# Block-sparse preparation: powers and scores as row tiles, scores in the score ring, another order of pieces

### What does this kernel compute?

```python
x = x + _L0_attn_a_ref(_layernorm(x, axis=-1), ...)
...
x = x + _L1_attn_a_ref(_layernorm(x, axis=-1), ...)      # the block-sparse stage
...
def _L1_attn_a_ref(hidden_states, ...):
    ...
    q = proj(Wq, bq)
    k = proj(Wk, bk)
    v = proj(Wv, bv)
    gates = jax.nn.sigmoid(hidden_states @ Wg + bg)
    ck = k.reshape(B, nh, nblocks, BLOCK, hd).mean(axis=3)
    cv = v.reshape(B, nh, nblocks, BLOCK, hd).mean(axis=3)
    compressed_out = _attn(q, ck, cv)
    scale = 1.0 / jnp.sqrt(jnp.asarray(hd, q.dtype))
    imp = jnp.einsum('bhqd,bhkd->bhqk', q, ck) * scale
    block_scores = jax.nn.softmax(imp, axis=-1).sum(axis=2)
    _, idx = jax.lax.top_k(block_scores, TOPK)
    ...
    selected_out = _attn(q, sel_k, sel_v)
    ...
    sliding_out = _attn(q, k, v, mask=wmask[None, None])
    out = g[..., 0:1] * compressed_out + g[..., 1:2] * selected_out + g[..., 2:3] * sliding_out
    out = out.transpose(0, 2, 1, 3).reshape(B, L, H)
    return out @ Wo + bo
```

### Which lines change?

The powers multiply 32 rows for each quad instead of 128, on four row groups of the array, one matmul after the other into four banks; the rows of peaks lie in the same row groups (`block_turn` writes 8 rows for each quad, 32 rows apart), and the second matmul of each quad takes 8 rows instead of 32. The block scores take 4 rows for each quad instead of 128. All four quads of a half are one piece now. The scores leave the key ring for the two double banks of the score ring, the key ring has its four banks from the beginning, and the spare matmuls between the first scores take a bank of the key ring ("heat"). The order in `attend_blocks` is another: the projections of q and k ahead of the first powers, `block_invert` of the first half ahead of the block peaks, `lay` behind the ranking.

```diff
-            for g in range(GROUPS):
-                yield "block_power", b, 0, g
-                if nxt:
-                    yield "qk", b + 1, g
-                if scored:
-                    yield "block_score", b - 1, 0, g
+            if nxt:
+                for i in range(4):
+                    yield "qk", b + 1, i
+            yield "block_power", b, 0
+            if scored:
+                yield "block_score", b - 1, 0
...
                 yield "v", b + 1, 0
                 yield "v", b + 1, 1
                 yield "table", b + 1
+            yield "block_power", b, 1
+            if nxt:
                 yield "means", b + 1
...
-            for g in range(GROUPS):
-                yield "block_power", b, 1, g
-                if nxt and g < 2:
-                    yield "lay", b + 1, g
             if scored:
-                for g in range(GROUPS):
-                    yield "block_score", b - 1, 1, g
+                yield "block_score", b - 1, 1
                 yield "sum_scores", b - 1
+            yield "block_invert", b, 0
             if nxt:
                 yield "block_peak", b + 1, 0
+                yield "block_peak", b + 1, 1
             if scored:
                 yield "lay_scores", b - 1
+                yield "rank", b - 1
             if nxt:
-                yield "block_peak", b + 1, 1
-            if scored:
-                yield "rank", b - 1
-            yield "block_invert", b, 0
+                for c in range(2):
+                    yield "lay", b + 1, c
             yield "block_out", b, 0
...
-            first = [piece for _ in range(units + lead) for piece in (*next_score(), ("warm", 2))]
+            first = [piece for n in range(units + lead) for piece in (*next_score(), ("heat", 2, n))]
             yield from among(first, [("block_keep", B - 1)], pick_blocks(B - 2))
-            yield "warm", 10
-            yield ("widen",)
+            yield "heat", 10, units + lead
...
-        key_ring, uses = Ring(banks(ps, 3, 4)), {}
+        key_ring, uses = Ring(banks(ps, 4, 4)), {}
...
-                 "block_power": (key_ring, "act", 1), ...
-                 "block_score": (key_ring, "dve", 1), ...
+                 "block_power": (key_ring, "act", GROUPS), ...
+                 "block_score": (score_ring, "dve", 2), ...
+                 "locate": (key_ring, "dve", 1), "heat": (key_ring, "pe", 1),
...
-                def block_power(b, half, g):
-                    use = one("block_power", b, half, g)
+                def block_power(b, half):
+                    mine = uses["block_power", b, half]
                     pe.wait_ge(*key_act.at(one("block_turn", b, half).over))
-                    wait_empty(pe, use, key_empty)
-                    pe.matmul(use.slot, mean_rows[:, b % 2, tile(g)], q_value[:, b % 2, columns(half)],
-                              start=True, stop=False)
-                    pe.matmul(use.slot, peak_spread[:, g, :], block_peak_rows[:, columns(half)], start=False,
-                              stop=True).then_inc(*key_full.one())
+                    for use in mine:
+                        wait_empty(pe, use, key_empty)
+                    for g, use in enumerate(mine):
+                        rows = of_head(g, 32)
+                        pe.matmul(use.slot, mean_rows[rows, b % 2, tile(g)], q_value[rows, b % 2, columns(half)],
+                                  start=True, stop=False)
+                    for g, use in enumerate(mine):
+                        rows = of_head(g, 2 * GROUP)
+                        pe.matmul(use.slot, peak_spread[rows, :], block_peak_rows[rows, columns(half)], start=False,
+                                  stop=True).then_inc(*key_full.one())
...
-                def score_of_blocks(b, half, g):
-                    use = one("block_score", b, half, g)
+                def score_of_blocks(b, half):
+                    mine = uses["block_score", b, half]
                     pe.wait_ge(*key_dve.at(one("block_invert", b, half).over))
-                    wait_empty(pe, use, key_empty)
-                    pe.matmul(use.slot, head_spread[:, g, :], block_inverse_rows[:, half, :],
-                              start=True, stop=True).then_inc(*key_full.one())
+                    for use in mine:
+                        wait_empty(pe, use, score_empty)
+                    for g in range(GROUPS):
+                        rows = of_head(g, GROUP)
+                        made = pe.matmul(mine[g // 2].slot[:, g % 2, :], head_spread[rows, :],
+                                         block_inverse_rows[rows, half, :], start=True, stop=True)
+                        if g % 2:
+                            made.then_inc(*score_full.one())
...
+                def dense(n, spare):
                     for _ in range(n):
-                        pe.matmul(spare, ident_bf[:], mask_q[:, 0].rearrange("p a k -> p (a k)"), start=True, stop=True)
+                        made = pe.matmul(spare, ident_bf[:], mask_q[:, 0].rearrange("p a k -> p (a k)"), start=True, stop=True)
+                    return made
+
+                def heat(n, turn):
+                    use = one("heat", n, turn)
+                    wait_empty(pe, use, key_empty)
+                    dense(n, use.slot).then_inc(*key_full.one())
```

More of the change, by code:

```diff
@@ L113, in __init__ @@
         self.before = [None] * len(slots)
-    def add(self, slot):
-        self.slots.append(slot)
-        self.before.append(None)
     def take(self, by):
@@ L135, in wait_empty @@
         by, count = use.earlier
-        pe.wait_ge(*empty[by].at(count))
+        if by != "pe":
+            pe.wait_ge(*empty[by].at(count))
 class Banks:
@@ L1930, in sparse_stage @@
         own = load("own", [P, HEADS])
-        peak_spread = load("peak_spread", [2 * HEADS, GROUPS, P], F16)
-        head_spread = load("head_spread", [P, GROUPS, P])
+        peak_spread = load("peak_spread", [P, P], F16)
+        head_spread = load("head_spread", [P, P])
         block_sum = load("block_sum", [P, 32])
@@ L1961, in sparse_stage @@
         block_peak_parts = sbuf("block_peak_parts", [P, TPB, HEADS, 2], F16)
-        block_peak_rows = sbuf("block_peak_rows", [2 * HEADS, T], F16)
+        block_peak_rows = sbuf("block_peak_rows", [P, T], F16)
         factor = sbuf("factor", [P, 3, BANK])
@@ L2094, in score_last_blocks @@
             for half in range(HALVES):
-                for g in range(GROUPS):
-                    yield [("block_score", b, half, g)]
+                yield [("block_score", b, half)]
+                yield from [[] for _ in range(GROUPS - 1)]
             yield [("sum_scores", b), ("lay_scores", b)]
@@ L2263, in sparse_stage @@
         for piece in schedule():
-            if piece[0] == "widen":
-                key_ring.add(ps[:, 7, :])
             if piece[0] == "divide" and piece[3]:
@@ L2365, in last_gates_in_ @@
                     else:
-                        sp.wait_ge(*key_full.at(one("block_power", B - 1, 1, GROUPS - 1).n))
+                        sp.wait_ge(*key_full.at(one("block_power", B - 1, 1).n))
                         sp.wait_ge(*gates_out.at(16))
@@ L2411, in spread @@
                     else:
-                        sp.wait_ge(*key_full.at(one("block_score", B - 1, HALVES - 1, GROUPS - 1).n))
+                        sp.wait_ge(*score_full.at(one("block_score", B - 1, HALVES - 1).n))
                         sp.wait_ge(*block_inverse_out.at(16 * GROUPS * B))
@@ L2575, in block_turn @@
                     for j in range(TPC):
-                        made = pe.matmul(use.slot[0:2 * HEADS, tile(j)], block_peak_parts[:, TPC * half + j].rearrange(
-                            "p h s -> p (h s)"), ident_half[:], start=True, stop=True)
+                        for g in range(GROUPS):
+                            heads = slice(GROUP * g, GROUP * (g + 1))
+                            made = pe.matmul(use.slot[of_head(g, 2 * GROUP), tile(j)],
+                                             block_peak_parts[:, TPC * half + j, heads].rearrange("p h s -> p (h s)"),
+                                             ident_half[:], start=True, stop=True)
                     made.then_inc(*key_full.one())
-                def block_power(b, half, g):
-                    use = one("block_power", b, half, g)
+                def block_power(b, half):
+                    mine = uses["block_power", b, half]
                     pe.wait_ge(*key_act.at(one("block_turn", b, half).over))
-                    wait_empty(pe, use, key_empty)
-                    pe.matmul(use.slot, mean_rows[:, b % 2, tile(g)], q_value[:, b % 2, columns(half)],
-                              start=True, stop=False)
-                    pe.matmul(use.slot, peak_spread[:, g, :], block_peak_rows[:, columns(half)], start=False,
-                              stop=True).then_inc(*key_full.one())
+                    for use in mine:
[8 more added lines that the diff above has]
```

(59 more changed lines are left out.)

8 lines of the change are left out of this document (4 added, 4 removed).

### What does the profiler show before the change?

The page is one execution under the profiler, slowest core; times in us unless marked ns, Lnnn a source line. Parts: engine busy times, 40 slices in busy tenths (PEclk is TensorE's granted clock), DMA queues, the critical chain, the costliest instruction groups (busy, mean ns, idle before and its releaser), DMA issues. The chain is left out here.

```text
span 3846.8 us, 92363 instructions
## 1 busy us (share of the span) xinstructions
PE 3196.8 (83%) x38488; PEld 1475.7 (38%) x38488; DVE 2798.6 (73%) x4270; ACT 2304.9 (60%) x3872; POOL 1268.2 (33%) x1048
## 2 busy tenths in 40 slices
PE   6999999899967777689979888888996676876799
PEld 2222222256521121146633233333455454654445
DVE  8898899587769999977756677766445667756743
ACT  3888888766554555456643287776655455543565
POOL 1101000045536687745544001121005564642100
PEclk7999999999967778789989799999997666655899
DMA  4101010000010001010026102211000000000100
GB/s 104 29 9 29 15 24 8 19 20 2 5 39 14 20 17 33 17 34 1 2 53 94 28 20 39 42 45 34 1 8 4 4 3 4 3 4 3 31 9 15
DMA packets 133701, 84.70 MB, mean 22 GB/s; under 512 B 89858, under 2 KB 104755, under 8 KB 133155
## 3 DMA queue, kind: packets, MB, share of 16 engines
q1 hardware_dynamic: 130598, 74.58, 8.9%
q0 software_dynamic: 2688, 4.20, 0.7%
HBM read 47.36 MB, written 18.01 MB: 17 GB/s over the span
## 5 line engine op out<-in xcount | busy, mean ns | idle before, releaser
L999 DVE TENSOR_REDUCE attn_peak_halves<-attn_ps 128x2 f32<-128x1024 f32 x512 | 601.5, 1219 | 56.1 <-PE attn_ps L830 48.4
L952 ACT ACTIVATE attn_weights<-attn_ps 128x512 f32<-128x512 f32 x1024 | 530.9, 602 | 99.0 <-PE attn_ps L858 99.0
L3863 POOL TENSOR_TENSOR delta_q<-delta_q,delta_weighted 128x512 f32<-128x512 f32 x240 | 324.5, 1378 | 258.1 <-ACT delta_weighted L4267 257.9
L1260 POOL TENSOR_TENSOR moe_hidden<-moe_exact,moe_hidden 128x512 f16<-128x512 f32 x256 | 296.8, 1163 | 332.2 <-ACT moe_hidden L1244 323.7
L3045 DVE TENSOR_REDUCE sparse_peak<-sparse_ps 128x4 f32<-128x1024 f32 x256 | 299.0, 1218 | 108.9 <-PE sparse_ps L2672 108.8
L254 PE MATMUL moe_ps<-moe_xT_halves,moe_w_halves 128*128 128x512 f16 x1536 | 364.0, 384 | 9.4 <-DVE moe_w_halves L1277 5.9
L1795 POOL TENSOR_TENSOR mamba_out_c<-mamba_states,mamba_c_rep 128x1024 f32<-128x1024 f32 x128 | 301.4, 2365 | 170.0 <-DVE mamba_states L1862 131.4
L858 PE MATMUL attn_ps<-attn_q_stack,attn_k_stack 50*128 50x512 f16 x1024 | 321.4, 386 | 28.3 <-ACT attn_weights L952 7.1
L254 PE MATMUL ffn_ps<-ffn_layers,ffn_h_halves 128*128 128x512 f16 x1536 | 335.1, 379 | 3.6 <-ACT ffn_gate L3348 3.6
L1581 PE MATMUL mamba_ps<-mamba_stack,mamba_spread 96*128 96x512 bf16 x512 | 196.7, 489 | 136.4 <-DVE mamba_states L1862 74.1
L1862 DVE TENSOR_TENSOR_SCAN mamba_states<-mamba_decays,mamba_ps 128x1024 f32<-128x1024 f32 x128 | 292.7, 2287 | 16.8
(11 more groups left out here) (490 smaller groups left out, 6342.1 us busy)
## 6 DMA issues: line engine op xcount, KB each, us to landing
mamba_stack<-mamba_parts SPq DMA_DIRECT2D x96, 128.0 KB, 2.4
sparse_factor<-sp_factor SPq DMA_DIRECT2D x18, 256.0 KB
sp_halves<-sparse_parts SPq DMA_DIRECT2D x8, 512.0 KB, 3.1
ffn_h<-in_h SPq DMA_DIRECT2D x4, 1024.0 KB, 7.9
attn_q_stack<-attn_halves SPq DMA_DIRECT2D x96, 32.0 KB
attn_k_stack<-attn_halves SPq DMA_DIRECT2D x96, 32.0 KB
attn_halves<-attn_hp SPq DMA_DIRECT2D x8, 384.0 KB, 3.1
attn_q_stack<-attn_peak_rows SPq DMA_DIRECT2D x128, 2.0 KB
```

Of the source, the lines that this page charges most:

```text
L952: act.activation(weights[:, at % 2, h, :], use.slot, ACT.Exp).then_inc(*key_act.one())
L999: dve.tensor_reduce(peak_halves[:, turn % PEAKS, keys, at:at + 2], use.slot, AX_X, ALU.max).then_inc(*score_dve.one())
L1260: pool.tensor_tensor(low, exact_sb[:, i % 3, :], hidden[:, i // EB % 3, i % EB, 0, :], ALU.subtract).then_inc(*hidden_low.one())
L3863: pool.tensor_tensor(so_far, so_far, weighted[:, half, :], ALU.add).then_inc(*long_added.one())
```

### How fast was the old version?

| | before |
|---|---|
| median of 3 runs | 3843.31 us (3843.13 to 3843.72) |
| the profiled execution, its own time | 3848.62 us |
| span of its trace | 3846.8 us |
| first block_power / first score of the attention, in the trace | 2002.16 us / 2141.39 us |
| first exponential of the attention | 2175.6 us |
| PE / DVE / ACT / POOL busy in the whole span | 83% / 73% / 60% / 33% |
| mean granted clock of TensorE | 0.866 |

### What happened to the run time?

Change in run time: -0.38%.

| | before | after |
|---|---|---|
| median (13 runs each, one chip) | 3842.89 us | 3831.28 us (3815.47 to 3838.51) |
| ratio to before, 95% interval | | 0.9962 (0.9950 to 0.9975) |
| the profiled execution / span of its trace | 3848.62 / 3846.8 us | 3835.41 / 3833.6 us |
| preparation, in the trace | 139.2 us | 115.0 us |
| first exponential of the attention, in the trace | 2175.6 us | 2155.0 us |

The kernel became faster: the two medians differ by 11.6 us (0.30%), and the recorded ratio, which is not simply that of the two medians, gives 0.38%, some 14.6 us (0.0038 x 3842.89); its interval, 0.25 to 0.50%, holds both. "Preparation" is always the time from the first power, or the first projection of batch 1 where that comes first, to the first score of the attention: 2002.16 to 2141.39 us before, 2005.83 to 2120.86 us after, so 24.2 us less.

The account below looks back on a forecast made before the run. The prediction took TensorE to bound the preparation: powers give back 26 us and scores 16 us, 42 us of TensorE time, of which about 28 us arrive (5, 8, 8, 7 by batch), giving 3815 us, between 3801 and 3833.

Parts of the forecast that it names:

- a DMA that holds both middle batches near 40 us: Middle batches of the preparation: a DMA share already 0.87 could keep them there, leaving about 12 us of gain.
- TensorE sets the pace of the preparation: Middle of the preparation: TensorE busy 36.1 of a 40 us iteration, VectorE 22.6 us, so TensorE's work is on the path.
- The 40 us that the forecast took for an iteration: Length of one iteration in the middle of the preparation before the change, with TensorE busy 36.1 us of it.
- Float32 row tiles overlap as 16-bit ones do: Powers and scores: four float32 row tiles cost one matmul's stream, about 0.9 us, or eight weight loads, 1.5 us, whichever is longer.
- The forecast way to a slower kernel: Float32 row tiles don't overlap: powers keep 5.5 us, bank waits add 12 us, 3855 us; slower got chance 0.04.
- Four powers in 2.2 us, four scores in 1.7 us: TensorE in each half: four powers with peaks fall from 5.5 us, four scores from 3.70 us, to these times.
- The count of eight halves: Preparation: eight halves give back 26 us from powers and 16 us from scores, 42 us of TensorE time.
- About 28 us of it arrive: Of 42 us TensorE time, 5 us reach the end in the first batch, 8 in each middle one, 7 in the last.
- the 31 us that the forecast gave a full iteration: Full iteration of the preparation: falls from 40 us to about this, as VectorE's 22.6 us with waits needs nearly 30.
- Taking four banks at once costs waits, and gaps cost some clock: Powers in four key banks: each waits for the evictions before it, one or two microseconds; clock loss given no size.
- The stages behind simply start earlier: Stages behind the preparation: TensorE's work there is on the path, so they begin sooner; no loss was sized.

### Why the prediction held, and where its steps missed

The kernel became 0.38% faster (95%: 0.25 to 0.50%; the medians alone differ by 0.30%). The main cause is that the powers and the block scores of four quads now pass TensorE side by side: with the same order, rings and grouping but powers and scores over full rows the preparation took 137.6 us, with row tiles 115.0 us, and before the change 139.2 us. Order, rings, grouping and the row tiles of the peaks gave 1.6 us without them. Nor do the row tiles gain without the new order: as single pieces in the old order they made the preparation 20 us longer. The forecast, 3815 us between 3801 and 3833, holds the measured median of 3831.28 us with 1.7 us to spare: the forecast gain was 28 us, the measured one 11.6 us by the medians and 14.6 us by the ratio. That it falls inside is partly luck. The only reason given for a gain as small as 12 us was a DMA that holds both middle batches near 40 us; they took 30.3 and 35.7 us, and what is missing lies mostly behind the preparation, where the forecast allowed for nothing.

- *TensorE sets the pace of the preparation.* Right for the kernel before, where it was busy 128.6 of 139.2 us. The 40 us that the forecast took for an iteration reach some 9 us into the last batch; in the third batch itself it was busy 38.0 of 39.7 us.
- *Float32 row tiles overlap as 16-bit ones do.* Right. Four powers' float32 matmuls take 0.94 us from one piece to the next, against 3.60 us over full rows. The forecast way to a slower kernel, tiles that don't overlap, did not come about. The Trainium skill, TensorEngine Tiling (Array Packing), section Theoretical Speedup, gives up to four times for a contraction of 32 rows or fewer; these 3.8 times agree.
- *Four powers in 2.2 us, four scores in 1.7 us, because of weight loads of 193 ns each.* Mis-sized: four powers take 1.16 us up to the scores that follow, and four scores 1.07 us. The loads overlap too: 48 of them, 230 ns each in the mean, are 3.1 us of busy time. The count of eight halves was off as well: the scores of six halves lie in the preparation, those of the last two behind the first exponential, so that the forecast's own prices make 38 us there and not 42. Busy time times clock, an estimate of TensorE's work at full clock, fell from 128.6 x 0.98 = 126.0 to 93.5 x 0.84 = 78.6 us, by 47 us. Of these, 36.7 us are the row tiles of powers and scores; the other 10.7 us are gone already in the kernel that has those over full rows.
- *About 28 us of it arrive, 5, 8, 8 and 7 us in the four batches.* 24.2 us arrived in the preparation, 3.5, 9.5, 4.0 and 7.2. The second batch fell to 30.3 us, about the 31 us that the forecast gave a full iteration. The miss is the third batch, which stayed at 35.7 us, at a clock of 0.86 and with the DMA engines busy 94% of the time. The forecast had feared in one sentence that the DMA could hold the middle batches. In the changed kernel TensorE waits only 1.4 us for the DMA of the chosen blocks, but little can be won above it: with the inverse sums of the second halves in another ring of banks, which took the waits for the reciprocal away, TensorE waited 8.5 us for that DMA instead, with spare matmuls that raised the clock to 0.93 it waited 10.7 us, and only when the piece that waits for the DMA was moved into the last batch as well did the preparation fall, to 111.7 and 111.4 us.
- *Taking four banks at once costs waits, and gaps cost some clock.* Right in kind, and the clock cost more than the "some" of the forecast. TensorE stands 0.95 us ahead of six of the eight sets of powers until ScalarE has emptied a bank, and it does so with full rows as well: its idle time in the preparation was 10.7 us before, 18.8 us with the new order and full rows, 21.5 us with the row tiles. The clock fell from 0.98 to 0.84, and of the 36.7 us of work that the row tiles of powers and scores remove the clock took 11.4 us and waits 2.7 us. The Trainium skill, TensorEngine Tiling (Array Packing), section PSUM Bottleneck, says that after such a speedup emptying PSUM may become the limit. The trace agrees in part: with the row tiles TensorE waits 1.94 and 1.07 us for score banks that VectorE's sums still read, which it does not with full rows.
- *The stages behind simply start earlier.* This step failed. The preparation is 24 us shorter in each of two traces, and two comparisons of the whole time give 11.6 us by the medians and 14.6 and 15.0 us by the ratios: some 10 to 13 us are lost outside it. The delta stage, the longest of the stages behind, whose code is unchanged, took 728.5 and 731.6 us in the traces of after against 720.4 and 716.3 us in those of before, in the mean 11.7 us more, which is about the difference. Over all the kernels traced it lies between 713 and 734 us. The loss does not come with every shorter preparation: with spare matmuls in the gaps the preparation was 19.3 us shorter than before and the whole some 21 us (ratio 0.9945, 0.9925 to 0.9965). Why a kernel gets a long or a short delta stage was not settled, and the cause of the loss stays open.

### What carries over to other kernels?

Here row tiles paid only where they stood next to each other on TensorE with a bank each; one at a time a float32 matmul over 32 rows took 1.12 us, as over 128 rows, and the kernel with such single tiles was 0.6% slower. When an engine that sets the pace is relieved of a third of its work, look at once for the next two floors, here a reciprocal that holds a bank and a DMA chain: removing only one of them showed nothing, and each looked harmless until the other was gone. A stretch that is measured in the trace tells more about what a change does than the whole time, where an unchanged stage differs by 20 us from kernel to kernel; but the stretch does not say what reaches the end, and here about half of it did.

### What did the runs show of the hardware that was not expected?

- The granted clock can fall, and stay low, while TensorE is busy all the time. With single row tiles of 4 to 32 rows between full matmuls it fell to 0.50 (1.2 GHz) shortly after a wait of 1.26 us, stayed there in a stretch with 16.00 of 16.00 us busy, rose for some 3 us and fell again without a wait in between. Over the whole preparation it was 0.73 (146.6 of 159.3 us busy), where full matmuls in the same places had 0.98, with a like wait of 1.17 us at the same point and no fall there. The Trainium skill, TensorE: Matmul & The Clock Gate, section What's actually happening, says that activity releases the throttle; the trace does not agree here, as through the 16.00 us that it shows as wholly busy the throttle was not released.
- The delta stage ran 713.1 to 734.2 us in eleven traces, with the same code, at a mean granted clock of 0.64 to 0.67.
